# Layer 1 of a two-layer graph network: an even schedule of edge turns and node batches

### What does this kernel compute?

```python
h = layernorm(x)
seg = dst * 8 + edge_type                         # mean per node and edge type
mean = segment_sum(h[src], seg) / max(count, 1)
x = x + relu(einsum('nri,rio->no', mean, W) + h @ W_root + bias)
q = layernorm(x)
probs = softmax(q @ gate_w + gate_b)              # 8 experts, top 2 of them
cw = top2(probs)
x = x + sum_e cw[:, e] * (gelu(q @ W1[e] + b1[e]) @ W2[e] + b2[e])
```

### Which lines change?

The number of turns that must run before the first batch's units, so that no later batch is reached too early, is computed once (`lead_turns`). These turns run bare. Then 11 passes of a loop with a hinted back edge have exactly four turns, with the units of a dense and a routed batch; two more turns carry the units of the twelfth dense batch's first part. Each turn sits in a condition on its number, with its units alone in the other case. The last two batches are written out behind the turns, their pieces in an interleaved order with the last experts of the twelfth dense batch, in other PSUM banks. GpSimd's wait for the stores of the output moves behind its first gathers of routed rows. The diff, cut to its core (the bodies `dense_units` and `routed_units` hold the same slots as `odd` and `even` before, on each engine):

```diff
+PAIRS = ND - 1
...
+        lead_turns = sb("lead_turns", [1, 1], I32)
...
-        def turns_of_step(eng, b, turn, early=None, late=None):
-
+        def turns_of_step(eng, b, turn):
 
             done = eng.value_load(turns[0:1, bass.ds(b, 1)], min_val=0, max_val=TURNS)
             need = eng.value_load(turns[0:1, bass.ds(b + 1, 1)], min_val=0, max_val=TURNS)
-            if early is None:
-                with eng.If(need > done):
-                    with eng.Fori(done, need) as i:
-                        turn(i, {})
-                return
-            for n, units in enumerate((early, late)):
-                with eng.If(need > done + n):
-
-                    turn(eng.value_load(turns[0:1, bass.ds(b, 1)], min_val=0, max_val=TURNS - 1 - n) + n, units)
-
-                with eng.If(done + (n + 1) > need):
-                    alone(units)
-            with eng.If(need > done + 2):
-                with eng.Fori(done + 2, need) as i:
+            with eng.If(need > done):
+                with eng.Fori(done, need) as i:
                     turn(i, {})
+
+        def turn_of_pair(eng, t, turn, units):
+
+            with eng.If(t < TURNS):
+                eng.reg_mov(turn_reg[eng.engine], t)
+                turn(eng.snap(turn_reg[eng.engine], min_val=0, max_val=TURNS - 1), units)
+            with eng.If(t + 1 > TURNS):
+                alone(units)
...
-        def steps(eng, first, odd, even, weights_in=lambda: None):
-
-            first()
+        def all_turns(eng, turn, pair, last_pair, weights_in=lambda: None):
+
+            lead = eng.value_load(lead_turns[0:1, 0:1], min_val=0, max_val=TURNS)
+            with eng.If(lead > 0):
+                with eng.Fori(0, lead) as i:
+                    turn(i, {})
             weights_in()
-            with eng.Fori(0, ND) as i:
-                odd(i, i * 2 + 1)
-                even(i, i * 2 + 2)
-
-
+            with nc.Fori(0, PAIRS, engines=bass.OrderedEngineSet([eng.engine]), hint_back_edge=True) as i:
+                for n, units in enumerate(pair(i)):
+                    turn_of_pair(eng, lead + (i * 4 + n), turn, units)
+            for n, units in enumerate(last_pair(PAIRS)):
+                turn_of_pair(eng, lead + (PAIRS * 4 + n), turn, units)
+            done = lead + (PAIRS * 4 + 2)
+            with eng.If(done < TURNS):
+                with eng.Fori(done, TURNS) as i:
+                    eng.reg_mov(turn_reg[eng.engine], i)
+                    turn(eng.snap(turn_reg[eng.engine], min_val=0, max_val=TURNS - 1), {})
...
             pool.wait_ge(s["q_out"], 16 * NB)
-            pool.wait_ge(s["o_out"], 16 * NB)
...
                 for t in range(2):
                     gather_rows(u, t)
+            pool.wait_ge(s["o_out"], 16 * NB)
             tiles(0, first=True)
...
-            transpose_q(NB - 1)
-            logit_products(NB - 1, 1)
-            ranks(NS - 1, bank[5])
-            for c in range(4):
-                fill_lists(NS - 1, c, bank[4], tail_row[:, c, :], tail_col[:, c, :, :])
-                if c == 0:
-                    pe.matmul(bank[6][:, 0:NE], ones[:, :], picked[:, 0, :], start=True, stop=True
-                              ).then_inc(s["total_ps"], 1)
...
+            transpose_q(NB - 2, bank[7])
+            logit_products(NB - 2, 1, bank[7])
+            hidden(PAIRS, 5)
+            ranks(NS - 2, bank[2])
+            output(PAIRS, 4)
+            tail_lists(NS - 2, bank[3])
+            hidden(PAIRS, 6)
+            transpose_q(NB - 1, bank[0])
+            logit_products(NB - 1, 1, bank[0])
+            output(PAIRS, 5)
+            transpose_gates(NB - 2, 1)
+            gated_biases(NB - 2)
+            hidden(PAIRS, 7)
+            ranks(NS - 1, bank[2])
+            output(PAIRS, 6)
+            tail_lists(NS - 1, bank[3])
+            pe.matmul(bank[1][:, 0:NE], ones[:, :], picked[:, 0, :], start=True, stop=True).then_inc(s["total_ps"], 1)
+            output(PAIRS, 7)
             transpose_gates(NB - 1, 1)
             gated_biases(NB - 1)
...
+            v.tensor_tensor(ahead[:, :], turns_f[:, 0:NB - 1], bound[:, 0:NB - 1], ALU.subtract)
+            dve.drain()
+            v.tensor_reduce(lead_f[:, :], ahead[:, :], AX.X, ALU.max)
+            dve.drain()
+            v.tensor_scalar(lead_turns[:, :], lead_f[:, :], 1.0, 0.0, ALU.add, ALU.max)
...
+            norm(NB - 2)
+            make_q(NB - 2)
+            read_logits(NB - 2, bank[7])
+            make_gates(NB - 2, 1)
+            make_picks(False)
+            place(NS - 2, NB - 2, False, bank[2])
+            tail_marks()
+            add_expert(PAIRS, 4)
             norm(NB - 1)
             make_q(NB - 1)
-            read_logits(NB - 1)
+            gates_copied(NB - 2)
+            grow_lists(NS - 2, bank[3])
+            read_logits(NB - 1, bank[0])
+            add_expert(PAIRS, 5)
+            start_output(NB - 2).then_inc(s["sums_out"], 1)
             make_gates(NB - 1, 1)
             make_picks(True)
-            place(NS - 1, NB - 1, True, bank[5])
-            for c in range(4):
-                mark(c, tail_row[:, c, :], tail_col[:, c, :, :])
-            gates_copied(NB - 1)
+            place(NS - 1, NB - 1, True, bank[2])
+            tail_marks()
+            add_expert(PAIRS, 6)
...
                 if u < 2:
                     stage_W1(0, u)
+                if u == 1:
+                    add_expert(PAIRS, 7)
+                    finished()
+                    gates_copied(NB - 1)
                 if u == 2:
                     start_output(NB - 1).then_inc(s["sums_out"], 1)
```

More of the change, by code:

```diff
@@ L117, in gnn_ffn_two_layers @@
         turns_f = sb("turns_f", [1, NB], F32, early_stages)
+        ahead = sb("ahead", [1, NB - 1], F32, early_stages)
+        lead_f = sb("lead_f", [1, 1], F32, early_stages)
         chosen = sb("chosen", [1, 2], I32, early_stages)
@@ L440, in alone @@
                 run(units, k)
-        def steps(eng, first, odd, even, weights_in=lambda: None):
-            first()
-            weights_in()
-            with eng.Fori(0, ND) as i:
-                odd(i, i * 2 + 1)
-                even(i, i * 2 + 2)
+        def all_turns(eng, turn, pair, last_pair, weights_in=lambda: None):
[3 more added lines that the diff above has]
+                    turn(i, {})
+            weights_in()
+            with nc.Fori(0, PAIRS, engines=bass.OrderedEngineSet([eng.engine]), hint_back_edge=True) as i:
[8 more added lines that the diff above has]
+                    turn(eng.snap(turn_reg[eng.engine], min_val=0, max_val=TURNS - 1), {})
+        turn_reg = {e.engine: e.alloc_register(f"turn_{n}") for n, e in
+                    (("pe", nc.tensor), ("dve", nc.vector), ("act", nc.scalar), ("sp", nc.sync))}
         extra_dve = nc.vector.alloc_register("extra_dve")
@@ L621, in load_x2, with pair, last_pair @@
                 sp.dma_start(x2in[:, :, :], tiles_of(x2_dram)[:, bass.ds(b * 2, 2), :]).then_inc(s["x2_in"], 16)
[L623 to L630, removed]
+            def pair(i):
+                return ({4: [lambda: load_x2(i * 2 + 1, True)]}, {},
+                        {4: [lambda: load_x2(i * 2 + 2, True)]}, {})
+            def last_pair(i):
+                return {4: [lambda: load_x2(i * 2 + 1, True)]}, {}
+            load_x2(0)
+            all_turns(sp, turn, pair, last_pair)
+            load_x2(NB - 1, True)
             sp.wait_ge(s["o_out"], 16 * NB)
@@ L719, in spread, with transposed @@
                 nc.scalar.activation(sd[:, :], sd[:, :], ACT.Sqrt).then_inc(s["x3_sd"], 1)
-            def transposed(b, side):
+            def transposed(b, side, ps):
                 act.wait_ge(s["qT_ps"], b + 2)
-                nc.scalar.copy(qT[:, side, :, :].rearrange("p k t -> p (k t)"), bank[7][:, :]).then_inc(s["qT_sb"], 1)
+                nc.scalar.copy(qT[:, side, :, :].rearrange("p k t -> p (k t)"), ps[:, :]).then_inc(s["qT_sb"], 1)
             def exps(b):
@@ L747, in store_dense, with dense_units @@
                 store_rows(i * 2)
-            def first():
-                turns_of_step(act, 0, lambda i, units: act_turn(act, 1, i))
-            def odd(i, b):
+            def dense_units(i):
                 def h(e):
                     return lambda: hidden(i, e)
-                turns_of_step(act, b, lambda t, units: act_turn(act, 1, t, units),
-                              {0: [lambda: spread(i * 2)], 1: [lambda: transposed(i * 2, 0), lambda: store_q(i * 2)],
-                               3: [lambda: exps(i * 2), h(0)], 5: [h(1)], 7: [h(2)]}, {2: [h(3)], 5: [h(4)]})
@@ L760, in even, with routed_units @@
-            def even(i, b):
+                return ({0: [lambda: spread(i * 2)],
+                         1: [lambda: transposed(i * 2, 0, bank[7]), lambda: store_q(i * 2)],
+                         3: [lambda: exps(i * 2), h(0)], 5: [h(1)], 7: [h(2)]}, {2: [h(3)], 5: [h(4)]})
+            def routed_units(i):
                 def h(e):
                     return lambda: hidden(i, e)
```

(103 more changed lines are left out.)

### What did one profiled run look like?

One profiled execution on the slowest core, in us unless ns is written; L12 is line 12 of the kernel. 1 busy time (PEld: TensorE's weight loads), 2 busy tenths in 40 slices (PEclk: granted clock), 3 DMA queues, 4 the chain that ended last, 5 costly groups with the idle time before them and its releaser, 6 DMA issues.

```text
span 5978.5 us, 76621 instructions
## 1 busy us (share of the span) xinstructions
PE 4274.1 (71%) x16792; PEld 3158.9 (53%) x16793; DVE 2491.6 (42%) x8604; ACT 1566.1 (26%) x3732; POOL 3198.0 (53%) x3340
## 2 busy tenths in 40 slices
PE   3665666566666599999677777677777777787586
PEld 2444444444444366666465556555565555565475
DVE  6444444444444322222354444444454443544311
ACT  2444444444444322222111111111111111111121
POOL 5777777777777400000465555565655554655054
PEclk9777778877887799999888888888888888888798
DMA  5333333333333311121533333333333332333033
GB/s 178 105 105 104 104 104 105 105 104 105 105 105 104 92 65 72 70 79 74 165 110 91 93 96 90 96 97 93 101 89 91 95 97 71 101 88 86 24 56 46
DMA packets 260913, 562.12 MB, mean 94 GB/s; under 512 B 64929, under 2 KB 119595, under 8 KB 260468
## 3 DMA queue, kind: packets, MB, share of 16 engines
q0 software_dynamic: 162816, 428.03, 25.9%
q1 hardware_dynamic: 77652, 107.15, 5.2%
q10 hardware_dynamic: 20000, 21.50, 1.1%
HBM read 469.39 MB, written 87.03 MB: 93 GB/s over the span
## 4 chain that ended last, share of the span: by engine, by line
PE 46%; POOL 16%; issue 13%; DVE 9%; DVEq 7%; DMA 6%; ACT 2%; POOLq 0%; SPq 0%; ACTq 0%
PE bank L381 18%; POOL G L270 16%; PE bank L894 6%; PE bank L925 5%; PE bank L936 5%; DMA out_dram<-G,S 4%; PE bank L878 3%; PE bank L867 3%; DVE S L316 2%; PE bank L375 2%; DVEq L254 1%; DMA G<-table,idx_slot 1%; PE bank L825 1%; DVE acc L335 1%; DMA typ_rows<-in_typ_flat 1%
## 5 line engine op out<-in xcount | busy, mean ns | idle before, releaser
L270 POOL DMA_INDIRECT G<-table,idx_slot x3136 | 2982.7, 951 | 1653.6 <-issue 950.8
L381 PE MATMUL bank<-G,S 128*128 128x264 f32 (+1 forms) x7040 | 2140.3, 459 | 1007.9 <-DVE S L310 512.4
L381 PEld LDWEIGHTS bank<-G,S 128*128 128x128 f32 x7040 | 1532.8, 227 | 1498.2 <-issue 1038.7
L335 DVE TENSOR_TENSOR acc<-acc,bank 128x264 f32 (+1 forms) x880 | 374.4, 425 | 1042.3 <-PE bank L381 948.5
L290 ACT ACTIVATE G<-G,w_e 128x256 f32<-128x256 f32 x1568 | 666.5, 496 | 0.0
L316 DVE SCALAR_TENSOR_TENSOR S<-iota,rel_node,bank 128x128 f32<-128x128 f32 x1760 | 494.1, 343 | 404.4 <-PE bank L375 359.4
L375 PE MATMUL bank<-invT,TT 24*128 x1760 | 190.2, 237 | 400.5 <-DVE TT L329 400.4
L489 POOL TENSOR_TENSOR ln_rs<-ln_ve,minus_half 128x2 f32<-128x2 f32 x50 | 34.8, 697 | 804.9 <-DVE ln_ve L1296 804.9
L712 ACT ACTIVATE qh<-bank,b1e 128x256 f32<-128x256 f32 x384 | 161.2, 471 | 1128.7 <-PE bank L925 1128.5
L310 DVE TENSOR_SCALAR S<-iota,rel_node 128x128 f32<-128x128 f32 x1760 | 399.2, 303 | 34.3
L375 PEld LDWEIGHTS bank<-invT,TT 24*128 24x128 bf16 x1760 | 111.2, 101 | 545.6 <-issue 542.0
(11 more groups left out here) (245 smaller groups left out, 3212.6 us busy)
## 6 DMA issues: line engine op xcount, KB each, us to landing
table<-Y SPq DMA_DIRECT2D x200, 256.0 KB, 2.0
G<-table,idx_slot POOLq DMA_INDIRECT x3136, 2.7
typ_rows<-in_typ_flat SPq DMA_DIRECT2D x392, 48.0 KB
wx<-in_W ACTq DMA_DIRECT2D x16, 512.0 KB, 14.1
wx<-in_x SPq DMA_DIRECT2D x5, 1280.0 KB, 13.6
table<-acc SPq DMA_DIRECT2D x5, 1280.0 KB, 6.0
x_dram<-wx SPq DMA_DIRECT2D x25, 256.0 KB, 2.2
q<-x_dram SPq DMA_DIRECT2D x25, 256.0 KB, 3.2
```

The lines of the kernel that those rows point to most:

```text
L270: pool.indirect_dma_start(G[:, k, j, 0:D], None, table[:, :], bass.IndirectOffsetOnAxis(ap=idx_slot[:, k, j:j + 1], axis=0),).then_inc(gat ...
L335: return nc.vector.tensor_tensor(rows, rows, ps[:, 0:width], ALU.add)
L381: last = pe.matmul(ps[:, 0:width], S[:, slot, j, :], G[:, k, j, 0:width], start=(j == 0), stop=(j == 3))
```

### How fast was the old version?

| | us |
|---|---|
| time before, median of 3 (5973.1 to 5995.59) | 5992.6 |
| the profiled execution, its own time | 5980.4 |
| its span | 5978.5 |
| TensorE busy in the span | 4274.1 (71%) |
| GpSimd busy | 3198.0 (53%) |
| VectorE busy | 2491.6 (42%) |
| ScalarE busy | 1566.1 (26%) |

### What happened to the run time?

Change in run time: -3.0%.

The changed kernel takes 5808.7 us (median, 5800.6 to 5819.0) beside 5992.7 before: a ratio of 0.9701, 95% interval 0.9675 to 0.9726, 184 us less.

The account below looks back on a forecast made before the run. Steps were taken as bound by TensorE and VectorE alternating, with idle issue at the seams, not by GpSimd. Earlier end 24 + end 31 + seams 40 = 95 us off 5992.6: about 5895 us, 8 in 10 between 5815 and 5955.

Parts of the forecast that it names:

- four terms: Across layer 1: 19 us from uneven steps, 44 from a bare turn, 31 at the written-out end, 40 at the seams.
- a price to pay: Ahead of the loop a third bare turn is added, at the gathers' 40 us.
- 1 us a turn: At seams, value loads, surplus-loop skip and unhinted back edge go: 1 us per turn, 46 turns, about 40 us.
- Uneven steps: Second to last-but-one step: 2419 us before, 2400 for 22 even steps, so 19 us go.
- The bare (third, unit-less) turn: In the last-but-one step, about 44 of 126 us were a third turn without units, which goes.
- The third bare turn ahead of the loop: Before the loop, one more turn without units is added, costing the gathers' 40 us.
- The end: Last two batches to first routed gather: 106 us becomes 75 by interleaving and gathering before the last stores, 31 us saved.
- The danger that did not come: At each turn, new conditional and skipped lone-units code cost 2 us more: 92 us, about 6030 us; slower 0.06.

### Why was the forecast right in its direction and wrong in its size?

The forecast was 95 us less, 5895 us, with a range from 5815 to 5955; measured were 184 us less, 5808.7, a ratio of 0.9701 (0.9675 to 0.9726). The sum of the forecast had four terms and a price to pay.

**The main cause: starting a step became cheap.** Most of the gain came from the 22 middle steps, which fell from 109.1 to 103.0 us when they had two turns: 134 of the 180 us that the span lost. The time lay at the seams, where VectorE stood idle ahead of a step's first type matrix and TensorE waited behind it: 12.0 us at a pass of the loop and 6.7 at the other step start before, 4.9 and 2.2 after, summed over the 44 seams 260.5 us and 131.6. With a surplus turn that never runs (the third turn of a step) put back behind every second turn, and nothing else, the kernel took 5893.0 us instead of 5808.7, the 22 steps 78 us more, and one of the two queues that bring instructions moved 207 packets instead of 163 (before: 220; the other queue goes the same way). So jumping over that code was the larger part. TensorE's busy time in these steps was the same before and after, 1811.4 and 1809.8 us, so its granted clock (0.85 and 0.87) is not the cause. With the loads of `turns` put back alone it took 5825.9 us, the steps 28 us more. With both, and the loop's end unhinted, it took 5914.2 us, the idle at the 44 seams was 266.6 us, and 117 of the 134 us were back; 17 us stay unassigned.

**The step that failed: 1 us a turn.** The forecast named the right things (value loads, the skip over the surplus loop, the back edge), and put 40 us on them: from two idle pieces of 3.9 and 4.6 us it guessed that 1 us would go for each of 46 turns. Measured were 134 us over 44 turns, 3.0 us a turn. The piece of 3.9 us was a right one to look at, but a quarter of it was taken for the gain, and the rest of the seam was left out. It is the idle time behind the branch over the surplus turn at one pass start; the idle time there is 11.96 us in all, with 3.6 us more behind the loop's end and about 2 us of loads. And such a piece went whole: at a pass start looked at before and after, the 3.99 us behind that branch are gone, the loop's end went from 3.58 to 2.28, the loads are gone, and only the skip over the lone units is as it was (0.44 and 0.50). (The 4.6 us stood elsewhere, at the end of the turns, and became 2.9.) The waits view of before had the size in it, 286.1 us of VectorE's idle time ahead of a turn's type matrices with a longest piece of 13.7. The mechanism was right, the size off by a factor of three.

**The hint was at most a small part.** The forecast counted the unhinted back edge among the costs. Without the hint the changed kernel took 5786.0 us (ratio to before 0.9672, 0.9655 to 0.9688), no slower than with it: the idle time at a pass's start rose by 0.9 us in the mean and the seams inside a pass fell by 0.2 to 0.3. In the kernel before, the hint alone gave 0.28% (0.18 to 0.38), some 17 us.

**What a jump costs.** Putting back a jump over a turn's code put back 44 instruction packets and 3.1 to 3.8 us of idle time at each seam that has it, and this idle time stands right behind the branch (3.82 us at one pass start). The Trainium skill, page "Runtime: NRT & Kernel Launch", section "Instruction fetch mechanics", says that a taken branch to a target outside the engine's two-block window stalls it until the block there is fetched. The trace agrees in that packets and idle time come and go together; where the targets lie, no run here shows. The Trainium skill, page "Advanced Engine Details and Errata", section "Control Flow Timing", gives a compare-and-branch as about 108 ns. The branches at the seams looked at took 0.05 to 0.13 us themselves, near that; the idle time behind the one over a turn comes on top.

**Even steps and bare turns: right, a little off.** Uneven steps were put at 19 us, which is what 22 steps of 109.1 us leave of 2419.0. The bare (third, unit-less) turn that went from the last-but-one step was put at 44 us; that stretch lost 34.2. The third bare turn ahead of the loop was put at 40 us, by the gathers' pace; it cost 35.2.

**The end: about the size, not the reason.** The forecast said 31 us by interleaving the last two batches and by gathering ahead of the last stores; 28.1 us to the first gather and 24.9 to the first rows added were measured. That this is near is in part luck. With the two batches in sequence that stretch grew by 7.0 us only, and the kernel took 5812.2 us, the same within the scatter. The rest is in the trace of before. A gather stood 7.3 us ready behind the last store, 0.8 after the change, and half of this gain came back as a longer way from the gather to the first added rows. Four idle pieces behind branches, 11.3 us together, became one of 2.85: they are of the kind that the seams have, and the forecast did not count them here. And two list pieces waited 1.88 us each for a product that used the same buffer. These parts were read, not tried.

**The danger that did not come.** The forecast's way to a slower kernel was that the new condition and the skipped lone units at each turn cost 2 us more. But the kernel before had a condition and a skip over lone units at each turn already. The idle time behind that skip was 0.44 and 0.14 us at two step starts before and 0.50 and 0.27 after, and the seams between the two turns of a step stayed at 2.4 us in the mean, with 2.4 to 2.8 before.

### What carries over to other kernels?

Where a loop's engines read how many rounds to run, the code of the rounds that seldom run can be paid for by every pass that jumps over it: fix the count, put the surplus ahead of or behind the loop, and the jump goes. To size such a change, list the idle time at each seam by its place in the pass, not one seam and not the share, and read in the chain behind which branch each piece stands. Here one seam in four held 12 us; the pieces that the change takes away, summed over all seams, are what it can give. A hint on a loop's end is tried by itself before it is credited.

### What did the runs show of the hardware that was not expected?

Code that is never run cost about 84 us in 22 jumps on each of four engines (3.1 to 3.8 us of VectorE's idle time each), while a jump over the lone units left 0.5 us at most. The branch itself takes 0.05 to 0.13 us; the time stands as idle time behind it. Hinting the loop's back edge shortened the idle time behind the loop's end (2.28 us at one pass start, 3.77 without the hint), but the branches inside a pass took about 0.13 us with it instead of 0.05 to 0.07, and the changed kernel gained no time: a pass's start still stood idle for 5.4 us with the hint and 6.3 without, beside 2.2 to 2.4 and 1.9 to 2.2 at the seams inside a pass. Two loads of a value and one more ahead of the turn lengthened the seam by 2.1 us.
